# Attention and ternary feed-forward on one core: the last token block joined to the main program block, VectorE's two-SBUF-operand operations placed between its two maxima, and another order of the first stack loads

## The edit

The last four tiles lose their own block. Their tiles of SBUF (`LastTiles`) lie over `k_st`, `q_st` and `e`. Each tile's attention output is loaded in one piece per part, the first three while the last units are still in the transposes and products; the output projections of tiles 0 and 1 stand in TensorE's program before the last product with the values, that of tile 2 behind it, and each tile is transposed alone. The first product of the hidden layer still waits for all four tiles. The down projection waits for each hidden chunk by itself and has four banks. VectorE's `split_x_lo(1)`, `split_wo_lo`, `compare` and `make_ternary` move from the end of a unit to the place between its two maxima, in the next unit. The queue loads the first two heads' stacks of the first softmax between the stores of jobs 2 and 3.

```diff
 def main_block(...):
-    k_st = sb("k_st", [3 * DH, G, 2, S], F32R)
-    q_st = sb("q_st", [3 * DH, G, 2, QB], F32R)
+    with ExitStack() as place:
+        place_sb, _ = scopes(nc, place)
+        k_st = place_sb("k_st", [3 * DH, G, 2, S], F32R)
+        q_st = place_sb("q_st", [3 * DH, G, 2, QB], F32R)
+        e = place_sb("e", [P, E_RING, 2, S], F32)
+    tail = LastTiles(nc, ctx)
...
+    def last_project(pe, tt):
+        pe.wait_ge(exped[tt // 2], UNITS)
+        pe.wait_ge(l_o_in[tt], 32)
+        k = 0
+        for op, wp in ((tail.o_hi, ffn.wo_hi), (tail.o_hi, ffn.wo_lo), (tail.o_lo, ffn.wo_hi)):
+            for c in range(KC):
+                last = nc.tensor.matmul(psum[:, tt, :], op[:, c, tt * P:(tt + 1) * P], wp[:, c, :], start=k == 0, stop=k == 3 * KC - 1)
+                k += 1
+        last.then_inc(l_projected, 1)
+
+    def last_flip(pe, tt):
+        pe.wait_ge(evacuated[tt % 2], UNITS)
+        if tt >= 2:
+            pe.wait_ge(l_y_lo_ok, tt - 1)
+        pe.wait_ge(l_normed, tt + 1)
+        for c in range(KC):
+            last = nc.tensor.transpose(psum[:, l_flip_bank[tt % 2], c * P:(c + 1) * P], tail.y[:, tt, c * P:(c + 1) * P], ident[:])
+        last.then_inc(l_flipped, 1)
+
+    def last_hidden(pe, f):
+        if f == 0:
+            pe.wait_ge(l_y_lo_ok, QT)
...
+    def last_down(pe, tt):
+        k = 0
+        for f in range(FC):
+            pe.wait_ge(l_g_lo_ok, f + 1)
+            for gp in (tail.g_hi, tail.g_lo):
+                last = nc.tensor.matmul(psum[:, l_down_bank[tt], :], gp[:, f, tt * P:(tt + 1) * P], ffn.w2[:, f, :],
+                                        start=k == 0, stop=k == 2 * FC - 1)
+                k += 1
+        last.then_inc(l_down, 1)
...
     def tensor_program(pe):
...
                 side_job(pe, u - 1 + a, 1 - a)
+            if u in (UNITS + 1, UNITS + 2):
+                last_project(pe, u - UNITS - 1)
+        last_project(pe, 2)
+        last_flip(pe, 0)
+        last_flip(pe, 1)
+        last_project(pe, 3)
+        last_flip(pe, 2)
+        last_flip(pe, 3)
+        for f in range(FC):
+            last_hidden(pe, f)
+        for tt in range(QT):
+            last_down(pe, tt)
...
+    def between_halves(dve, u):
+
+        if FIRST_X1_SLOT < u <= FIRST_X1_SLOT + KC:
+            split_x_lo(dve, 1, u - 1 - FIRST_X1_SLOT)
+        for c in range(KC):
+            if u == wo_at(c) + 2:
+                split_wo_lo(dve, c)
+        for k in range(3 * TERN_CHUNKS):
+            if u == tern_at(k):
+                compare(dve, k)
+            if u == tern_at(k) + 1:
+                make_ternary(dve, k)
...
                 if u < UNITS:
                     maximum(dve, u, a)
                 if a == 0:
+                    between_halves(dve, u)
...
-            if FIRST_X1_SLOT <= u < FIRST_X1_SLOT + KC:
-                split_x_lo(dve, 1, u - FIRST_X1_SLOT)
-            for c in range(KC):
-                if u == wo_at(c) + 1:
-                    split_wo_lo(dve, c)
             for k in range(3 * TERN_CHUNKS):
                 if u == sum_at(k):
                     sum_chunk(dve, k)
-                if u == tern_at(k) - 1:
-                    compare(dve, k)
-                if u == tern_at(k):
-                    make_ternary(dve, k)
+        vector_tail(dve)
...
     def sync_program(sp):
...
-        for a in range(2):
-            for p in range(3 * a, 3 * a + 3):
-                store_job(sp, p)
-            for h in range(G):
+        for p in range(3):
+            store_job(sp, p)
+        load_first_stack(sp, 0, 0)
+        load_first_stack(sp, 0, 1)
+        for p in range(3, HEAD_JOBS):
+            store_job(sp, p)
+        load_first_stack(sp, 1, 0)
+        load_first_stack(sp, 1, 1)
+        for h in range(2, G):
+            for a in range(2):
                 load_first_stack(sp, a, h)
...
-                if u == tern_at(k) + 1:
+                if u == tern_at(k) + 2:
                     store_ternary(sp, k)
...
+            if u == UNITS:
+                for a in range(2):
+                    sp.wait_ge(scored[a], UNITS)
+                load_last_tile(sp, 0)
+                load_last_tile(sp, 1)
+                sp.dma_start(tail.res[:], x[T - QB:T, :].rearrange("(c p) d -> p c d", p=P)).then_inc(l_res_in, 16)
+            if u == UNITS + 3:
+                load_last_tile(sp, 2)
+        load_last_tile(sp, 3)
```

More of the change, by code:

```diff
@@ L204, in __init__ @@
         self.res = sb("t_res", [P, D], F32)
+class LastTiles:
+    SIZE = 4 * (2 * KC * QB + 3 * QT * D + 4 * QB) + 2 * (2 * KC * QB + 2 * FC * QB)
+    def __init__(self, nc, ctx):
+        sb, _ = scopes(nc, ctx)
+        self.o_hi = sb("l_o_hi", [P, KC, QB], F32R)
+        self.o_lo = sb("l_o_lo", [P, KC, QB], F32R)
+        self.res = sb("l_res", [P, QT, D], F32)
+        self.y = sb("l_y", [P, QT, D], F32)
+        self.z = sb("l_z", [P, QT, D], F32)
+        self.y_hi = sb("l_y_hi", [P, KC, QB], F16)
+        self.y_lo = sb("l_y_lo", [P, KC, QB], F16)
+        self.th = sb("l_th", [P, 2, QB], F32)
+        self.gated = sb("l_gated", [P, 2, QB], F32)
+        self.g_hi = sb("l_g_hi", [P, FC, QB], F16)
+        self.g_lo = sb("l_g_lo", [P, FC, QB], F16)
 def main_block(nc, ctx, x, xT, w5, woT, lam, wff, qk, vs, oT, wq, facs, ident, ones, out, psum, proj, tern, tok, ffn):
     sb, sem = scopes(nc, ctx)
-    k_st = sb("k_st", [3 * DH, G, 2, S], F32R)
-    q_st = sb("q_st", [3 * DH, G, 2, QB], F32R)
+    with ExitStack() as place:
[4 more added lines that the diff above has]
+    tail = LastTiles(nc, ctx)
+    sb("filler3", [P, 2 * G * (S + QB) + 2 * E_RING * S - LastTiles.SIZE // 4], F32)
     v_st = sb("v_st", [P, SC, P], F32)
-    e = sb("e", [P, E_RING, 2, S], F32)
     mixT = sb("mixT", [P, T_RING, SC, P], F32)
@@ L240, in main_block @@
     wo_raw = sb("wo_raw", [P, D], F32)
+    l_stats = sb("l_stats", [P, QT, 6], F32)
+    l_mv = sb("l_mv", [P, 2, QT, 2], F32)
+    l_rstd = sb("l_rstd", [P, 2, QT], F32)
     score_bank = [psum[:, 2 * a:2 * a + 2, :] for a in range(2)]
@@ L321, in main_block @@
     out_stored = sem("f_out_stored")
+    l_o_in = [sem(f"l_o_in{tt}") for tt in range(QT)]
+    l_res_in = sem("l_res_in")
+    l_projected = sem("l_projected")
+    l_step = sem("l_step")
+    l_stat = sem("l_stat")
+    l_powed = sem("l_powed")
+    l_normed = sem("l_normed")
+    l_flipped = sem("l_flipped")
+    l_y_hi_ok = sem("l_y_hi_ok")
+    l_y_lo_ok = sem("l_y_lo_ok")
+    l_hidden = sem("l_hidden")
+    l_tanhed = sem("l_tanhed")
+    l_gate_half = sem("l_gate_half")
+    l_gate_ok = sem("l_gate_ok")
+    l_g_hi_ok = sem("l_g_hi_ok")
+    l_g_lo_ok = sem("l_g_lo_ok")
+    l_down = sem("l_down")
+    l_stored = sem("l_stored")
+    l_flip_bank = [4, 5]
+    l_hidden_banks = [(6, 7), (2, 3)]
+    l_down_bank = [0, 1, 4, 5]
     def gate_width(g):
@@ L490, in side_job @@
             down_part(pe, s, k, which, part_)
+    def last_project(pe, tt):
[18 more added lines that the diff above has]
+            pe.wait_ge(l_y_lo_ok, QT)
+            pe.wait_ge(step[1], 2 * NTILE)
+            pe.wait_ge(o_lo_ok, NQ)
+        elif f == 1:
+            pe.wait_ge(l_step, 2 * QT)
+        else:
+            pe.wait_ge(l_gate_ok, f - 1)
+        for m in range(2):
+            k = 0
+            for yp in (tail.y_hi, tail.y_lo):
+                for c in range(KC):
+                    last = nc.tensor.matmul(psum[:, l_hidden_banks[f % 2][m], :], ffn.w13[:, m, c, f * P:(f + 1) * P], yp[:, c, :],
+                                            start=k == 0, stop=k == 2 * KC - 1)
+                    k += 1
+            last.then_inc(l_hidden, 1)
+    def last_down(pe, tt):
+        k = 0
+        for f in range(FC):
[3 more added lines that the diff above has]
+                                        start=k == 0, stop=k == 2 * FC - 1)
+                k += 1
+        last.then_inc(l_down, 1)
     def tensor_program(pe):
@@ L615, in scalar_take, with last_y_hi, last_tanh, last_gate_hi @@
             tanh(act, s, k, which)
+    def last_y_hi(act, tt):
+        act.wait_ge(l_flipped, tt + 1)
+        nc.scalar.activation(tail.y_hi[:, :, tt * P:(tt + 1) * P], psum[:, l_flip_bank[tt % 2], :].rearrange("p (c t) -> p c t", c=KC),
+                             ACT.Copy, scale=XSCALE).then_inc(l_y_hi_ok, 1)
+    def last_tanh(act, f):
+        act.wait_ge(l_hidden, 2 * f + 1)
+        if f >= 2:
+            act.wait_ge(l_gate_half, f - 1)
+        nc.scalar.activation(tail.th[:, f % 2, :], psum[:, l_hidden_banks[f % 2][0], :], ACT.Tanh, scale=facs[:, 0:1]).then_inc(l_tanhed, 1)
+    def last_gate_hi(act, f):
+        act.wait_ge(l_gate_ok, f + 1)
+        nc.scalar.activation(tail.g_hi[:, f, :], tail.gated[:, f % 2, :], ACT.Copy).then_inc(l_g_hi_ok, 1)
     def scalar_program(act):
@@ L652, in scalar_program @@
                     normalise(act, t, 1)
+        for tt in range(QT):
+            last_y_hi(act, tt)
+        for f in range(FC):
+            last_tanh(act, f)
+            if f:
```

(157 more changed lines are left out.)

## The program it belongs to

```python
q1 = _heads(x @ q1_w.T, B, S)
k1 = _heads(x @ k1_w.T, B, S)
q2 = _heads(x @ q2_w.T, B, S)
k2 = _heads(x @ k2_w.T, B, S)
v = _heads(x @ v_w.T, B, S)
attn1 = softmax(einsum('bhqd,bhkd->bhqk', q1, k1) / sqrt(32))
attn2 = softmax(einsum('bhqd,bhkd->bhqk', q2, k2) / sqrt(32))
out = einsum('bhqk,bhkd->bhqd', attn1 - lam * attn2, v)
x = _layernorm(x + out.reshape(B, S, 512) @ o_w.T)
def ternary_quant(w):
    s = mean(abs(w))
    return clip(round(w / s), -1, 1) * s
g = silu(x @ w1q.T) * (x @ w3q.T)
x = _layernorm(x + g @ w2q.T)
```

## The kernel as it stood

| what | before |
|---|---|
| median of three executions | 1357.23 us |
| the profiled execution: its own time / its span | 1354.32 / 1352.5 us |
| PE busy | 1207.3 us (89%) |
| DVE busy | 1037.9 us (77%) |
| ACT busy | 1010.3 us (75%) |
| POOL busy | 978.4 us (72%) |
| L858, GpSimd's addition 128x1024, x254 | mean 2382 ns |
| L855, GpSimd's multiplication 128x1024, x254 | mean 1119 ns |
| L658, VectorE's maximum, x512 | mean 1217 ns |
| from 215 to 510 us: ACT L513 waited for nmax (DVE L658) | 86.6 us in 50 waits |
| from 215 to 510 us: POOL L855 waited for coef (DVE L669) | 83.3 us in 48 waits |
| from 215 to 510 us: PE L376 waited for e (ACT L513) | 22.5 us in 24 waits |
| maxima L658 begun from 100 to 215 us, and from 215 to 510 us (two in each unit) | 47, and 106 |
| x_lo (L686), x4 of 215 to 510 us / the first of the kernel | mean 2232 / 1230 ns |
| wo_lo (L755), x4 | mean 1502 ns |
| second half of the first unit's scores begins | 48.73 us |
| first weight load behind the first stacks issued | 56.14 us |
| exponentials of the third unit begin, behind a split of that weight | 59.60 us |

### Its profile

The page is one execution under the profiler, slowest core; times in us unless marked ns, Lnnn a source line. Parts: engine busy times, 40 slices in busy tenths (PEclk is TensorE's granted clock), DMA queues, the critical chain, the costliest instruction groups (busy, mean ns, idle before and its releaser), DMA issues. The chain is left out here.

```text
span 1352.5 us, 30428 instructions
## 1 busy us (share of the span) xinstructions
PE 1207.3 (89%) x11410; PEld 944.7 (70%) x11410; DVE 1037.9 (77%) x1863; ACT 1010.3 (75%) x2007; POOL 978.4 (72%) x642
## 2 busy tenths in 40 slices
PE   6599999989888898887999999999999999999497
PEld 4587787779666676665777777777777777777343
DVE  2387788888888888777788888888888888887333
ACT  3387787667767777787888989989989889897030
POOL 2387787657767778788788888888888888885021
PEclk9799999979999999998999999999999999999799
DMA  5669767594594784857161717161717171610300
GB/s 194 203 192 266 223 192 212 192 228 131 165 251 141 208 239 143 224 175 172 48 157 48 180 32 173 56 157 48 176 37 171 51 162 50 157 33 9 105 0 32
DMA packets 130275, 190.51 MB, mean 141 GB/s; under 512 B 14544, under 2 KB 70864, under 8 KB 129744
## 3 DMA queue, kind: packets, MB, share of 16 engines
q1 hardware_dynamic: 130128, 188.55, 50.9%
HBM read 133.83 MB, written 54.66 MB: 139 GB/s over the span
## 5 line engine op out<-in xcount | busy, mean ns | idle before, releaser
L513 ACT ACTIVATE e<-psum,nmax 128x1024 f32<-128x1024 f32 x512 | 574.0, 1121 | 221.0 <-DVE nmax L658 217.7
L658 DVE TENSOR_REDUCE nmax<-psum 128x1 f32<-128x1024 f32 x512 | 623.2, 1217 | 92.5 <-PE psum L376 90.0
L858 POOL TENSOR_TENSOR e<-e 128x1024 f32<-128x1024 f32 x254 | 605.0, 2382 | 21.2
L855 POOL TENSOR_SCALAR e<-e,coef 128x1024 f32<-128x1024 f32 x254 | 284.3, 1119 | 238.7 <-DVE coef L669 237.7
L376 PE MATMUL psum<-k_st,q_st 96*128 96x512 f32 x1024 | 369.2, 442 | 78.1 <-ACT e L513 50.2
L389 PE MATMUL psum<-ident,e 128*128 128x128 f32 x2048 | 316.4, 277 | 0.8 <-ACT mixT L521 0.8
L389 PEld LDWEIGHTS psum<-ident,e 128*128 128x128 f32 x2048 | 249.6, 142 | 86.7 <-issue 27.9
L521 ACT ACTIVATE mixT<-psum 128x512 f32<-128x512 f32 x512 | 307.6, 601 | 2.3 <-PE psum L389 2.3
L376 PEld LDWEIGHTS psum<-k_st,q_st 96*128 96x128 f32 x1024 | 168.2, 192 | 136.7 <-ACT e L513 64.3
L420 PE MATMUL psum<-mixT,v_st 128*32 128x128 f32 x4096 | 125.6, 275 | 2.5
L420 PEld LDWEIGHTS psum<-mixT,v_st 128*32 128x32 f32 x4096 | 108.4, 110 | 15.8 <-DVE f_g_lo L749 8.3
(11 more groups left out here) (106 smaller groups left out, 1275.5 us busy)
## 6 DMA issues: line engine op xcount, KB each, us to landing
k_st<-qk_parts SPq DMA_DIRECT2D x180, 256.0 KB, 6.3
q_st<-qk_parts SPq DMA_DIRECT2D x180, 128.0 KB, 4.6
q_raw<-in_wff SPq DMA_DIRECT2D x48, 352.0 KB, 3.7
qk_parts<-p_out_lo SPq DMA_DIRECT2D x64, 256.0 KB, 2.9
qk_parts<-p_out_hi SPq DMA_DIRECT2D x64, 256.0 KB, 3.3
p_w_raw<-in_w SPq DMA_DIRECT2D x40, 256.0 KB, 3.7
v_st<-v_rows SPq DMA_DIRECT2D x16, 512.0 KB, 4.1
w_ternary<-q_tern SPq DMA_DIRECT2D x24, 176.0 KB, 3.1
```

The costliest lines, as they stand in the source:

```text
L513: nc.scalar.activation(e[:, n % E_RING, a, :], score_bank[a].rearrange("p b k -> p (b k)"), ACT.Exp, bias=nmax[:, a, n % 2:n % 2 + 1], acc ...
L658: nc.vector.tensor_reduce(nmax[:, a, n % 2:n % 2 + 1], score_bank[a], axis=AX.XY, op=ALU.max, negate=True).then_inc(maxed[a], 1)
L855: nc.gpsimd.tensor_scalar(e[:, n % E_RING, 1, :], e[:, n % E_RING, 1, :], coef[:, n % SUMS:n % SUMS + 1], 1.0, ALU.mult, ALU.mult).then_in ...
L858: nc.gpsimd.tensor_tensor(e[:, n % E_RING, 0, :], e[:, n % E_RING, 0, :], e[:, n % E_RING, 1, :], ALU.add).then_inc(blended_pool, 1)
```

## A guess before measuring

VectorE was taken to bound the ternary units, with TensorE the next bound at about 4.9 us a unit. Savings of 24 us there, 13 at the end and 1 at the start sum to 38: 1319 us, range 1305 to 1336.

## Measured

The edit saved 2.8% of the run time.

The changed kernel takes 1319.36 us (median of four executions, 1315.64 to 1324.42) against 1357.47 us before (now the median of four): a ratio of 0.9722 with a 95% interval of 0.9678 to 0.9766, so 38 us less.

The account below looks back on a forecast made before the run.

Parts of the forecast that it names:

- The pace of the ternary units: From 215 to 510 us VectorE sets the pace at 5.57 us a unit; after the move TensorE bounds it.
- What GpSimd does between the maxima: Between VectorE's two maxima, ahead of the new coefficient, GpSimd is mostly done, so moved operations rarely meet its 2.4 us addition.
- The saving of VectorE's time: Comparisons fall by 1.1 us and subtractions by 1.0, 24 times each, eight splits by about 1: nearly 58 us of VectorE.
- The new bound: TensorE bounds ternary units at about 4.9 us; some 60 units give back at most 35 us, counted as 24.
- The end: Last attention output to hidden layer 17 us instead of 32, some 5 lost to projections, 2.7 won at down projection: 13 us.
- The start: Second softmax's first scores come about 5 us earlier, but the next weight load stays at 56 us: 1 us gained.
- The sum: Whole kernel: the gains of ternary units, end and start make 38 us, so 1319 us.
- The way to a slower kernel: Moved operations still meet GpSimd's, delaying coefficient and second maximum: 56 times 0.6 us, 34 against 14 gained, 1377 us; slower: 0.02.

## Review

### Why the prediction was right

- **The pace of the ternary units.** The prediction said that VectorE set the pace while the ternary weights are made, because 56 of its operations (24 comparisons, 24 subtractions, 8 splits) fell on GpSimd's addition, and that moving them from the end of a unit to the place between its two maxima would shift the pace to TensorE. That was so, and it is the main cause of the measured gain: with these operations moved and nothing else the kernel took 1331.5 us against 1357.5, 26 of the 38 us. VectorE's waits for TensorE's scores rose from 12.5 to 60.6 us (200 to 560 us), so VectorE no longer sets the pace. That it is the collision more than the place was shown by leaving the operations at the end of the unit and making GpSimd's coefficient only behind them: the comparison fell from 1648 to 578 ns at the median, the 62 units of the stage from 341.1 to 318.5 us, and the kernel from 1346.4 to 1326.7 us, against 1319.4 with the place moved instead. A later coefficient without shorter operations was not measured by itself, but the gain lay in the units that have such an operation (6.00 to 5.37 us), not in those without (3.80 to 4.42).

  In the timeline of the kernel before the collision looks like this (GpSimd's addition, then the comparison, then the next maximum):

```profile
336.74 2.38 POOL L858 TENSOR_TENSOR e<-e 128x1024 f32<-128x1024 f32 x1
336.75 2.75 DVE L780 TENSOR_SCALAR q_below<-q_raw,half 128x704 f16<-128x704 f32 x1
339.43 1.21 DVE L658 TENSOR_REDUCE nmax<-psum 128x1 f32<-128x1024 f32 x1
```

  The comparison begins 0.01 us behind the addition and ends 0.38 us behind it, at 2.75 us instead of the 0.575 that it needs alone, and the maximum that TensorE and ScalarE need has to wait.

- **What GpSimd does between the maxima.** The prediction said that it is mostly done there. This step held only in part. Of the 48 comparisons and subtractions 38 met a running addition before, and in the new place 25 still do. What changed as much is how much of the addition is left: it lengthened them by 1.23 us in the mean before and by 0.66 after.

- **The saving of VectorE's time was put too high.** The prediction said nearly 58 us if no collision stayed. From 200 to 560 us the 56 operations took 102.5 us before (46.6 for the subtractions, 41.0 for the comparisons, 8.9 and 6.0 for the splits) and 65.7 after (30.5, 24.5, 6.0, 4.7): 36.8 us less. The working was right (58.5 us lay above the least times), but 21.7 us of it stay. Four of the 48 comparisons and subtractions meet GpSimd's split of a projection weight, and 25 meet an addition that still runs when the first maximum is over, as here in the changed kernel:

```profile
384.07 2.39 POOL L1058 TENSOR_TENSOR e<-e 128x1024 f32<-128x1024 f32 x1
385.01 1.83 DVE L910 TENSOR_SCALAR q_below<-q_raw,half 128x704 f16<-128x704 f32 x1
```

- **The new bound.** The prediction took 4.9 us per unit from the stretch ahead of this one and counted 24 of at most 35 us; with its own 60 units and 0.67 us each the bound is 40, and 35 goes with the 53 units of the window. The units came to 5.18 us, 62 of them took 23.1 us less (341.3 to 318.2), and the moved operations alone gave 26. What keeps the units above 4.9 is in part a wait that was small before, TensorE's for the key stacks. What TensorE waited for from 200 to 560 us, in the changed kernel:

```profile
PE psum L425 <- DMA k_st<-qk_parts: 12.5, 5, 5.1
PE psum L412 <- DVE o_lo L837: 11.4, 11, 2.1
PE psum L425 <- ACT e L621: 4.8, 6, 1.3
```

  and in the kernel before:

```profile
PE psum L376 <- ACT e L513: 26.5, 29, 2.6
PE psum L363 <- DVE o_lo L707: 12.3, 12, 1.8
PE psum L376 <- DMA k_st<-qk_parts: 2.3, 1, 2.3
```

  The wait for ScalarE fell by 21.7 us, and that for the stacks rose by 10.2: when the units get faster, the stacks come too late.

- **The end.** Predicted 13 us; from the last maximum to the end the trace has 14.0 us less (115.1 to 101.1). Its terms came near: 16.4 us from the last attention output to the hidden layer where 17 was said; 5.1 us of delay up to the last attention output, where 5 was said for the projections put ahead of the last product; 3.0 us at the down projection where 2.7 was. In the kernel time it is less. With the new end and the new start, and the operations back in their old place, the kernel took 1346.4 us, 11 us less than before (an interval of 7 to 14). And with the operations moved and the old last block, the same stretch took 112.1 us, with a granted TensorE clock of 1.00 in the hidden layer against 0.96, so about 3 of the 14 us can come without the new end.

- **The start.** Predicted 1 us; with the old order of the stacks the kernel took 1317.5 us against 1319.4, so nothing that can be measured. The second softmax's first scores begin at 44.05 instead of 48.73 us, but ScalarE then waits 5.93 us for a weight load that comes no earlier, and the third unit's exponentials begin at 60.29 us, before at 59.60. In the traces the first maximum of unit 5 comes later, not earlier: at 73.1 us against 71.5 before. With the old order of the stacks it comes at 72.7, and with the old last block and the old order at 71.3, so this delay goes with the joined block and not with the order; its cause is open.

- **The sum.** 38 us were forecast and 38 measured. That it fits to the microsecond is in part luck: the moved operations gave 26 us and not 24, end and start together 11 and not 14, and four executions of the changed kernel spread over 9 us.

The way to a slower kernel, 56 collisions in the new place at 0.6 us each (34 us), came in part: there the 56 operations took 21.7 us more than their least times. But in the old place it had been 58.5 us, so the kernel did not get slower.

### What to carry to other kernels

When an operation's median is two or three times its least time, look in the timeline at what another engine does beside it: here an operation of 0.58 us took up to 2.8 us beside GpSimd's addition of 2.4 us. Then ask what starts the other engine's work, since a place in the order is good only by where that work is at that moment; starting the other work later gave about two thirds of the gain with the operation left where it was, and starting it earlier, with the operations in their new place, brought the kernel from 1319.4 to 1342.9 us, although the operations themselves took no longer than in the changed kernel (63.1 and 65.7 us). And work that becomes ready earlier paid nothing here, since the next load of the queue came no earlier.

### What was not expected of the hardware

When VectorE's moved operations and GpSimd's blend overlap, the one that begins second pays, and that can be chosen. With the moved operations one place later, behind the coefficient that releases GpSimd, GpSimd's multiplication (1125 ns in the mean) took 1466, VectorE's comparison was at 0.578 us at the median, and the kernel took 1313.8 us, no slower than the changed one. GpSimd had idle time to pay with: its wait for the coefficient fell from 80.6 to 53.1 us (200 to 560 us). I had expected this order to be 13 to 23 us slower.
